# Adding a bias in ScalarE's evictions instead of in matmuls, in a two-layer grouped-convolution stack

### What does this kernel compute?

```python
def layer(x, ...):                       # C = 512, B = 128, G = 8 groups
    h = group_conv1x1(x, w1, b1)         # 512 -> 128 channels
    h = relu(bn(h, bn1)); h = channel_shuffle(h, G)
    h = bn(bn(depthwise3x3(h, dw_w, dw_b), bn2), bn3)
    h = bn(group_conv1x1(h, w2, b2), bn4)   # 128 -> 512 channels
    return relu(x + h)
out = layer(layer(x, L0), L1)
```

### What was edited?

The bias matmuls of the middle go, four to a part and eight to a step. Each bank now signals by itself when its last transpose is in, and ScalarE evicts it by itself: four instructions a part instead of two, each with relu and a per-partition bias from `bias4_sb`, a column for each chunk of 128 channels. Semaphore counts are adapted. The preparation of the bias at the start stays whole.

```diff
                               start=True, stop=False, skip_group_check=True)
-                for r in range(CHUNKS):
-                    rows = slice(QUAD * r, QUAD * (r + 1))
-                    pe.matmul(ps[:, r, 0:b - a], bias_rows[rows, 0, P * r:P * (r + 1)], ones_rows[rows, 0:b - a],
-                              start=False, stop=False, skip_group_check=True)
                 for c in range(CHUNKS):
                     for t in range(n):
                         tr = pe.matmul(ps[:, c, TILE * t:TILE * (t + 1)],
                                        x_sb[:, uw, first + t, P * c:P * (c + 1)], ident_sb[0:TILE, 0:TILE],
                                        start=False, stop=True, is_transpose=True, skip_group_check=True)
-                    if c % 2 == 1:
-                        tr.then_inc(mid_filled, 1)
+                    tr.then_inc(mid_filled, 1)
...
-                        free = (mid_ready, 4 * w) if active(s, LAG_MID + 1) else None
+                        free = (mid_ready, 8 * w) if active(s, LAG_MID + 1) else None
...
-                    conv1(1, 0, src, (mid_ready, 4 * v + 2), (xt_ready, 4 * s) if active(s, 1) else (h_ready[1], 2 * v))
-                    conv1(1, 1, src, (mid_ready, 4 * v + 4), None)
+                    conv1(1, 0, src, (mid_ready, 8 * v + 4), (xt_ready, 4 * s) if active(s, 1) else (h_ready[1], 2 * v))
+                    conv1(1, 1, src, (mid_ready, 8 * v + 8), None)
                 if late:
-                    out_part(s, u, i, 0, (mid_ready, 4 * w + 2) if mid else (o_ready, 4 * z))
+                    out_part(s, u, i, 0, (mid_ready, 8 * w + 4) if mid else (o_ready, 4 * z))
...
-            def mid_pair(s, u, part, pair):
+            def mid_chunks(s, u, part):
                 w, uw = s - LAG_MID, (u - LAG_MID) % UNITS
-                act.wait_ge(mid_filled, 4 * w + 2 * part + pair + 1)
                 if active(s, LAG_MID + UNITS):
 
                     act.wait_ge(o_filled, 4 * (w - UNITS + 1))
                 a, b = span(part)
-                nc.scalar.activation(mid_sb[:, uw, 2 * pair:2 * pair + 2, a:b], ps[:, 2 * pair:2 * pair + 2, 0:b - a],
-                                     ACT.Relu).then_inc(mid_ready, 1)
+                for c in range(CHUNKS):
+                    act.wait_ge(mid_filled, 8 * w + 4 * part + c + 1)
+                    nc.scalar.activation(mid_sb[:, uw, c, a:b], ps[:, c, 0:b - a], ACT.Relu,
+                                         bias=bias4_sb[:, 0, c:c + 1]).then_inc(mid_ready, 1)
...
-                    mid_pair(s, u, 0, 0)
-                    mid_pair(s, u, 0, 1)
+                    mid_chunks(s, u, 0)
...
-                    mid_pair(s, u, 1, 0)
-                    mid_pair(s, u, 1, 1)
+                    mid_chunks(s, u, 1)
```

More of the change, by code:

```diff
@@ L213, in step @@
                         if active(s, LAG_MID):
-                            sp.wait_ge(mid_filled, 4 * (s - LAG_MID) + 2 * part + 2)
+                            sp.wait_ge(mid_filled, 8 * (s - LAG_MID) + 4 * part + 4)
                         load(s + 1, (u + 1) % UNITS, part)
@@ L231, in _, with move @@
                 nc.gpsimd.memset(h_sb[n][:, :, :], 0.0).then_inc(borders, 1)
-            def move(n, y, filled):
+            def move(n, y, filled, groups):
                 slot = y % 2
@@ L237, in move @@
                 if y >= 2:
-                    pool.wait_ge(filled, 4 * (y - 1))
+                    pool.wait_ge(filled, groups * (y - 1))
                 for r in range(P // QUAD):
@@ L245, in _ @@
                 if active(s, LAG_DW0):
-                    move(0, s - LAG_DW0, mid_filled)
+                    move(0, s - LAG_DW0, mid_filled, 8)
                 if active(s, LAG_DW1):
-                    move(1, s - LAG_DW1, o_filled)
+                    move(1, s - LAG_DW1, o_filled, 4)
         @block.tensor
@@ L385, in step @@
                 if mid:
-                    mid_part(s, u, i, 1, (o_ready, 4 * z + 2) if late else (mid_ready, 4 * w + 2))
+                    mid_part(s, u, i, 1, (o_ready, 4 * z + 2) if late else (mid_ready, 8 * w + 4))
                 if here:
@@ L390, in step @@
                 if late:
-                    out_part(s, u, i, 1, (mid_ready, 4 * w + 4) if mid else (o_ready, 4 * z + 2))
+                    out_part(s, u, i, 1, (mid_ready, 8 * w + 8) if mid else (o_ready, 4 * z + 2))
                 if here:
```

### Where does the old version spend its time?

The page is one execution under the profiler, slowest core; times in us unless marked ns, Lnnn a source line. Parts: engine busy times, 40 slices in busy tenths (PEclk is TensorE's granted clock), DMA queues, the critical chain, the costliest instruction groups (busy, mean ns, idle before and its releaser), DMA issues.

```text
span 2087.1 us, 73606 instructions
## 1 busy us (share of the span) xinstructions
PE 1990.0 (95%) x29730; PEld 1450.1 (69%) x29730; DVE 1974.7 (95%) x2135; ACT 1703.2 (82%) x2307; POOL 554.5 (27%) x1033
## 2 busy tenths in 40 slices
PE   3899999999999999999999999999999999999986
PEld 2567777777677777777777777777777777777765
DVE  4999999999999999999999999999999999999983
ACT  1778888888888888888888888888888888888864
POOL 1222222222222232232222222222222322222221
PEclk7999999999999999999999999999999999999997
DMA  5589999999999999999999999999999999999945
GB/s 129 134 241 261 259 260 263 264 256 259 261 259 260 259 262 262 260 257 262 259 262 258 262 259 262 259 263 256 260 261 260 261 262 260 261 262 257 258 158 161
DMA packets 243579, 518.19 MB, mean 248 GB/s; under 512 B 25984, under 2 KB 26240, under 8 KB 243328
## 3 DMA queue, kind: packets, MB, share of 16 engines
q1 hardware_dynamic: 210560, 411.39, 68.7%
q0 software_dynamic: 32768, 102.83, 18.6%
HBM read 205.84 MB, written 205.52 MB: 197 GB/s over the span
## 4 chain that ended last, share of the span: by engine, by line
PE 77%; issue 8%; ACT 7%; DVE 4%; DMA 3%; POOL 0%; ACTq 0%; SPq 0%; DVEq 0%
PE ps L323 17%; PE ps L301 16%; PE ps L355 11%; PE ps L315 11%; PE ps L345 9%; ACT out_sb L453 7%; PE ps L291 7%; PE ps L338 5%; DVE acc_sb L615 3%; DMA q_sb<-acc_sb 2%; PE ps L319 2%; POOL q_sb L242 0%; DMA x_sb<-x 0%; ACT h_sb L422 0%; PE ps L278 0%
## 5 line engine op out<-in xcount | busy, mean ns | idle before, releaser
L615 DVE SCALAR_TENSOR_TENSOR acc_sb<-h_sb,taps_sb,acc_sb 128x784 f32<-128x784 f32 x2048 | 1950.0, 1031 | 66.8 <-ACT h_sb L422 60.7
L242 POOL DMA_DIRECT2D q_sb<-acc_sb x1024 | 547.5, 537 | 1511.7 <-DVE acc_sb L615 1486.6
L453 ACT ACTIVATE out_sb<-ps 112x1024 f32<-112x1024 f32 (+1 forms) x512 | 441.4, 914 | 210.4 <-PE ps L355 210.4
L442 ACT ACTIVATE mid_sb<-ps 128x896 f32<-128x896 f32 (+1 forms) x512 | 394.7, 822 | 99.0 <-PE ps L323 99.0
L323 PEld LDWEIGHTS ps<-ident_sb,x_sb 112*128 112x128 f32 x3584 | 351.6, 143 | 105.5 <-issue 105.5
L291 PE MATMUL ps<-ident_sb,x_sb 112*128 112x112 f32 x3584 | 395.7, 262 | 11.3 <-DMA x_sb<-x 9.1
L323 PE MATMUL ps<-ident_sb,x_sb 112*128 112x112 f32 x3584 | 405.7, 265 | 0.0
L412 ACT COPY xt_sb<-ps 128x896 f32<-128x896 f32 (+1 forms) x512 | 392.7, 829 | 11.3 <-PE ps L291 10.9
L291 PEld LDWEIGHTS ps<-ident_sb,x_sb 112*128 112x128 f32 x3584 | 353.6, 142 | 23.5 <-issue 13.6
L422 ACT ACTIVATE h_sb<-ps,shift_c 128x448 f32<-128x448 f32 (+1 forms) x512 | 274.0, 591 | 35.7 <-PE ps L301 34.3
L315 PE MATMUL ps<-q_sb,w_sb 32*128 32x448 f32 (+1 forms) x2048 | 242.5, 541 | 42.8 <-ACT out_sb L453 20.9
(11 more groups left out here) (62 smaller groups left out, 220.1 us busy)
## 6 DMA issues: line engine op xcount, KB each, us to landing
x_sb<-x SPq DMA_DIRECT2D x128, 896.0 KB, 6.3
out<-out_sb SPq DMA_DIRECT2D x128, 896.0 KB, 4.9
q_sb<-acc_sb POOLq DMA_DIRECT2D x1024, 98.0 KB, 4.0
x_sb<-x SPq DMA_DIRECT2D x128, 672.0 KB, 7.3
out<-out_sb SPq DMA_DIRECT2D x128, 672.0 KB, 4.9
out_sb<-w SPq DMA_DIRECT2D x1, 128.0 KB, 6.3
ident_sb<-ident SPq DMA_DIRECT2D x1, 64.0 KB, 2.2
out_sb<-w SPq DMA_DIRECT2D x4, 16.0 KB, 5.2
```

The lines of the kernel that those rows point to most:

```text
L242: nc.gpsimd.dma_start(q_sb[n][QUAD * r:QUAD * (r + 1), slot, :], src).then_inc(q_moved[n][slot], 16)
L442: nc.scalar.activation(mid_sb[:, uw, 2 * pair:2 * pair + 2, a:b], ps[:, 2 * pair:2 * pair + 2, 0:b - a], ACT.Relu).then_inc(mid_ready, 1)
L453: nc.scalar.activation(dst.rearrange("p t (r c) -> p r t c", c=P), src, ACT.Relu).then_inc(o_ready, 1)
L615: nc.vector.scalar_tensor_tensor(out=total, in0=window, scalar=taps_sb[:, n, k:k + 1], in1=total, op0=ALU.mult, op1=ALU.add).then_inc(taps ...
```

### How fast was the old version?

| engine | busy us | share |
|---|---|---|
| PE (TensorE matmuls) | 1990.0 | 95% |
| DVE (VectorE) | 1974.7 | 95% |
| ACT (ScalarE) | 1703.2 | 82% |
| POOL (GpSimd) | 554.5 | 27% |

### What did the forecast say?

The TensorE-ScalarE loop over PSUM banks bounds the kernel, VectorE nearly tied. Of 0.39 us a step removed, about 0.1 us is lost again, leaving 0.2 to 0.3, or 28 us in all: 2060 us, range 2043 to 2090.

### What happened to the run time?

Change in run time: -1.0%.

The changed kernel takes 2066.59 us (median of four runs, 2058.98 to 2070.46), the kernel before 2087.39 us beside it. The ratio is 0.990, with a 95% interval of 0.9868 to 0.9932: 20.8 us faster. The profiled execution took 2070.46 us, the slowest of the four, with a span of 2068.7 us.

What follows compares the result with a forecast made beforehand.

Steps and rivals of the forecast that it cites:

- The size of the removed work: TensorE's loop with ScalarE: removing the bias matmuls saves 0.15 us in part 1, 0.24 in part 0, 0.39 a step.
- The cost of the evictions: ScalarE, middle: four single evictions take 2.23 us instead of 1.73, four of 336 pixels 1.85 instead of 1.35.
- The place of the loss: Middle's part 1: eviction ends 0.2 us later, losing about 0.1 of 0.15 us; part 0 keeps its 0.24 us.
- The bound set by VectorE: Steady state: VectorE is busy 390.74 of 400 us, so at most some 0.35 us a step can be won.
- 128 x 0.22 = 28 us: Whole kernel: 0.2 to 0.3 us a step remains, close to VectorE's bound, giving 28 us in total.
- The strongest case against it: ScalarE's single evictions never overlap: output part 1 starts some 0.4 us late, about 2135 us; slower by over 0.2%: chance 0.15.

### Why was the prediction right, and where it missed?

- **Main cause.** The eight bias matmuls of a step were on TensorE's path. With them taken away and nothing else changed, the kernel took 2049.32 us, against 2086.64 us for the kernel before beside it, and four steps, one image, went from 62.13 us to the 60.8 us that VectorE's taps need. The whole change reached only 2066.59 us (61.20 us an image), because ScalarE's evictions now carry a per-partition bias operand: the change without that operand took 2050.65 us. Splitting the evictions by bank alone did nothing (2086.48 us).
- **The size of the removed work was nearly right.** The prediction took 0.39 us a step from the chain of waits instead of the 1.35 us (173 us over 128 steps) of busy time. The runs gave 0.35 us: without the bias matmuls, and with VectorE's taps lightened so that it could not interfere, an image took 60.73 us. Part of the 0.39 us was overlap: the w2 matmuls of part 0, 0.99 us on the chain before the bias matmuls, now take 1.03 us there. The Trainium skill (TensorE: Matmul & The Clock Gate, section Why this matters for your kernels) says that matmuls on 32 rows each run concurrently when they sit at partitions 32i. The trace agrees: a bias matmul of 448 or 336 pixels lasts 642 ns on average, but four lengthened the chain by only 0.24 or 0.15 us.
- **The cost of the evictions was right.** Four of 448 pixels were to take 2.23 us, four of 336 pixels 1.85 us. They take 2.19 and 1.87 us. The operand's share is (1.87 - 1.50) / 4 = 0.09 us for each eviction. The Trainium skill (ScalarE: Activation LUTs, section What ACT_TABLE_LOAD costs) puts a `[128,1]` pointer operand at about 93 ns, and the trace agrees.
- **The place of the loss was right.** The prediction kept the gain of part 0 and gave back about 0.1 us in part 1, where the eviction must end before the next output may start in the same banks. The runs gave 0.11 us there (from the start of the middle to the start of the output 3.34 us with the bias operand and 3.23 us without it) and 0.13 us over a step. One reading behind it was off: the output's first matmul of part 1 began at 1312.60 us, and not at 1312.67, so the eviction had 0.27 us to spare and not 0.34. The eviction then ended 0.17 us later after the start of its fill, where 0.2 was predicted, and the fill was 0.15 us shorter; the output starts 0.06 us after the eviction's end, which makes up the 0.11 us.
- **The bound set by VectorE was right, but the changed kernel does not reach it.** 0.35 us a step was said to be all there is to win. VectorE's taps run without gaps at 60.77 us an image, 0.34 us a step below 62.13. The changed kernel stands at 61.20 us, paced by TensorE and ScalarE: with half of one tap in eight left out on VectorE it stayed at 61.24.
- **The step that missed** is "128 x 0.22 = 28 us", the steady gain taken for all 128 steps of the kernel. The steady state did gain 0.23 us a step. But in the profiled executions late steps took part of it (21.9 us won in 28 of the 32 images, where 26.0 us were due), and the fill of the pipeline lost 5.0 us instead of gaining (112.0 instead of 107.0 us from the first tap to the 106th). The total was 20.8 us instead of 28, still well inside the range of 2043 to 2090 us.
- **The strongest case against it did not come about.** Had the single evictions not overlapped at all, four would have taken 2.55 and 2.18 us and the kernel about 2135 us; they took 2.19 and 1.87 us, so they overlap.

Why the fill got longer was not isolated. In the profiled execution of the changed kernel TensorE waits there three times for the copy of layer 0's tap sums, 1.88, 2.44 and 3.06 us. The last two, as TensorE's timeline has them:

```profile
78.30 1.35 PE L315 MATMUL ps<-q_sb,w_sb 32*128 32x448 f32 x8 [2.44 <-DMA q_sb<-acc_sb]
...
120.73 1.88 PE L315 MATMUL ps<-q_sb,w_sb 32*128 32x448 f32 x8 [3.06 <-DMA q_sb<-acc_sb]
```

After each it works for a while at half clock. Windows of the changed kernel around the last (bounds, length, busy PE, PEld, DVE, ACT, POOL, then the granted clock):

```profile
117.00:120.70 3.70, 0.67 (x12) 0.05 (x4) 3.70 (x5) 1.56 (x3) 0.96 (x2) 0.89 1.02 291
120.70:123.00 2.30, 2.27 (x11) 0.98 (x12) 2.30 (x3) 0.95 (x1) 0.00 (x0) 0.50 0.58 219
123.00:126.00 3.00, 3.00 (x19) 2.63 (x22) 2.93 (x4) 2.08 (x4) 0.00 (x0) 0.50 0.07 20
```

The w2 matmuls took 1.88 us there instead of 1.03, and the transposes after them 3.25 us instead of 1.75. The kernel before waited twice in its fill, 2.82 and 2.37 us. Behind the second it had the w2 matmuls at 1.03 us, and the transposes at 3.25 us as well:

```profile
117.60 1.03 PE L315 MATMUL ps<-q_sb,w_sb 32*128 32x448 f32 x8 [2.37 <-DMA q_sb<-acc_sb]
```

With VectorE's taps in the changed kernel lightened (half of one tap in eight left out) the waits were 1.89, 1.29 and 1.41 us, with the lower clock behind the first alone. Over the fill the granted clock was 0.95 on average before, 0.92 with the change and 0.96 with the change and lighter taps, and the fill took 107.0, 112.0 and 103.8 us. That fits a TensorE that overtakes VectorE in the fill, stands idle, and works on at the lower of its two clock levels (1.2 instead of 2.4 GHz). The runs of the changed kernel spread over 11.5 us, so how much of the 5.0 us belongs to the change stays open.

### What carries over to other kernels?

Price the removal of small concurrent matmuls by what they add to the chain of waits, and not by their busy time: here 173 us of busy time were worth 37 us. A bias moved into an eviction is not free either: 0.09 us for each instruction with a per-partition operand. Here it cost time only in the part of the step where that eviction was the last thing that the bank's next user waited for, so compare the eviction's end with that user's start in each part of the step. When two limits lie within 2% of each other, measure the period of the steady state apart from the ends, since lighter work on VectorE shortened the total by 13 us here without touching the period.

### What was not expected of the hardware?

Twice as many eviction instructions cost ScalarE little if they carry no operand: four over 448 pixels take 1.82 us where two over twice that take 1.73 us, and four over 336 pixels 1.50 us where two take 1.35 us, so 0.05 to 0.08 us for each additional instruction. In ScalarE's busy time, splitting alone added 34.5 us for 512 additional instructions (1737.7 against 1703.2 us), and splitting with the operand 88.0 us. And behind waits of 2.37, 2.44 and 3.06 us in the fill of the pipeline TensorE's granted clock stood at 0.50, so that 16 transposes that otherwise take 1.75 us together took 3.06 to 3.25 us. Behind waits of 1.3 and 1.4 us it stayed at 1.00. With less work on VectorE a wait of 1.9 us was followed by the lower level in the changed kernel and not in the kernel before, so the length of the wait alone did not decide it.
